# One more of four normalised tiles on ScalarE in the feed-forward and first spectral stages

## The edit

`ACT_TILES` says how many of a group's four tiles ACT normalises; DVE takes the others. It becomes a pair, indexed by the group's parity j. In FFN1 and FFN2 it goes from 2 to (2, 3), in SPEC1 from 2 to (3, 3); LIN keeps 3. POOL also waits for ACT's normalisation in the first two batches of the softmax stage.

```diff
-        ACT_TILES = {FFN1: 2, LIN: 3, FFN2: 2, SPEC1: 2}
+        ACT_TILES = {FFN1: (2, 3), LIN: (3, 3), FFN2: (2, 3), SPEC1: (3, 3)}
...
-                if w == GT and above_0(n - 1):
+                if (w == GT or isinstance(n, int) and n < SOFT + 2) and above_0(n - 1):
                     pool.wait_ge(xn_act_ready, count(n - 1))
...
-                return lambda g, j: normalise(g + phase * G, lambda t: xg(g, t, 1), GT - ACT_TILES[phase], j)
+                return lambda g, j: normalise(g + phase * G, lambda t: xg(g, t, 1), GT - ACT_TILES[phase][j], j)
...
-                    for t in range(GT - ACT_TILES[phase], GT):
+                    for t in range(GT - ACT_TILES[phase][j], GT):
                         last = nc.scalar.activation(xn[:, j, t * D:(t + 1) * D], xg(g, t, 1), ACT.Identity,
                                                     bias=shift[:, j, t:t + 1], scale=rstd[:, j, t:t + 1])
```

## What the kernel has to compute

```python
def _layernorm(x, axis=-1, eps=1e-05):
    m = jnp.mean(x, axis=axis, keepdims=True)
    v = jnp.var(x, axis=axis, keepdims=True)
    return (x - m) / jnp.sqrt(v + eps)
...
x = x + 0.5 * _L0_ffn_ref(_layernorm(x))     # tanh(x @ W1 @ W2 @ W3 + bias)      stage FFN1
x = x + _L0_attn_ref(_layernorm(x))          # linear attention, 16 heads          stage LIN
x = x + 0.5 * _L0_ffn_ref(_layernorm(x))     #                                     stage FFN2
x = x + 0.5 * _L1_ffn_ref(_layernorm(x))     # real(ifft(fft(x) @ w)) + bias       stage SPEC1
x = x + _L1_attn_ref(_layernorm(x))          # causal softmax attention, 16 heads
x = x + 0.5 * _L1_ffn_ref(_layernorm(x))     # spectral product again
```

## Where the time went without the edit

| what | value |
|---|---|
| median of 3 runs | 1247.25 us (1246.82 to 1247.5) |
| profiled execution, its own time | 1245.56 us |
| its span | 1243.5 us |
| busy in the span | PE 95%, DVE 83%, ACT 80%, POOL 50% |
| mean granted TensorE clock | 0.992 of full speed |
| 187.0 to 191.7 us (FFN2), 4.70 us long | DVE busy 4.61, ACT 3.90, PE 3.52, POOL 3.71 us |
| 228 to 233 us (SPEC1), 5.00 us long | DVE busy 4.91, ACT 3.01, PE 3.62, POOL 3.21 us |

### Its profile

The page is one execution under the profiler, slowest core; times in us unless marked ns, Lnnn a source line. Parts: engine busy times, 40 slices in busy tenths (PEclk is TensorE's granted clock), DMA queues, the critical chain, the costliest instruction groups (busy, mean ns, idle before and its releaser), DMA issues.

```text
span 1243.5 us, 38272 instructions
## 1 busy us (share of the span) xinstructions
PE 1179.7 (95%) x10772; PEld 1027.9 (83%) x10772; DVE 1034.5 (83%) x4904; ACT 995.3 (80%) x3457; POOL 627.1 (50%) x963
## 2 busy tenths in 40 slices
PE   6699977789999999999999999999999999999996
PEld 5589866678888888888888888888888888888885
DVE  7888879978888888888888888888888888888884
ACT  5776748678888888888888888888888888888883
POOL 6644348644444555445554444555545544444443
PEclk9899989999999999999999999999999999999998
DMA  7000000000000000000000000000000000000000
GB/s 231 0 2 0 1 1 1 1 2 2 3 10 0 8 0 8 0 8 0 8 0 8 0 8 0 8 0 8 0 8 0 8 0 8 0 8 0 9 2 18
DMA packets 15243, 11.93 MB, mean 10 GB/s; under 512 B 788, under 2 KB 13400, under 8 KB 15192
## 3 DMA queue, kind: packets, MB, share of 16 engines
q1 hardware_dynamic: 15040, 11.32, 3.1%
q10 hardware_dynamic: 152, 0.00, 0.0%
HBM read 7.13 MB, written 4.19 MB: 9 GB/s over the span
## 4 chain that ended last, share of the span: by engine, by line
PE 83%; DVE 6%; issue 4%; ACT 4%; POOL 1%; SPq 1%; DMA 0%; ACTq 0%; DVEq 0%; POOLq 0%
PE ps L1148 15%; PE ps L1131 13%; PE ps L1157 10%; PE ps L1117 7%; PE ps L1100 7%; PE ps L1113 6%; PE ps L1102 5%; PE ps L1101 5%; PE ps L1139 2%; PE ps L1137 2%; PE ps L1138 2%; PE ps L984 2%; ACT xn L751 1%; PE ps L1001 1%; PE ps L1171 1%
## 5 line engine op out<-in xcount | busy, mean ns | idle before, releaser
L850 ACT ACTIVATE pr<-ps,neg_max 128x128 f32<-128x128 f32 (+1 forms) x1024 | 424.9, 429 | 111.3 <-DVE neg_max L562 111.3
L359 POOL TENSOR_TENSOR pr<-pr,rinv 128x256 f32<-128x256 f32 x256 | 157.9, 617 | 487.3 <-DVE rinv L570 487.3
L562 DVE CUSTOM_DVE_ANT_0 ps<-ps,mask 128x128 f32<-128x128 f32 (+1 forms) x1024 | 329.6, 390 | 0.6 <-issue 0.3
L361 POOL TENSOR_TENSOR pr<-pr,rinv 128x512 f32<-128x512 f32 x256 | 266.6, 1042 | 0.0
L577 DVE COPY pT<-ps 128x512 f32<-128x512 f32 x256 | 176.3, 689 | 63.5 <-PE ps L1131 62.7
L850 ACT ACTIVATION_READ_ACCUMULATOR pr<-ps,neg_max 128x1 f32 x1024 | 216.2, 211 | 0.0
L1131 PE MATMUL ps<-ident,pr 128*128 128x128 f32 x1536 | 210.4, 273 | 2.5 <-POOL pr L361 1.2
L1131 PEld LDWEIGHTS ps<-ident,pr 128*128 128x128 f32 x1536 | 179.6, 141 | 21.5 <-POOL pr L361 2.6
L1148 PE MATMUL ps<-pT,space 128*64 128x256 f32 (+1 forms) x2048 | 194.9, 332 | 0.8 <-ACT pT L859 0.5
L1148 PEld LDWEIGHTS ps<-pT,space 128*64 128x64 f32 x2048 | 126.8, 136 | 55.5 <-ACT pT L859 0.7
L1100 PE MATMUL ps<-x_hi,wqk_hi 128*128 128x256 f32 x512 | 167.9, 328 | 1.6 <-DVE x_lo L536 1.1
(11 more groups left out here) (171 smaller groups left out, 2640.7 us busy)
## 6 DMA issues: line engine op xcount, KB each, us to landing
out<-x_all SPq DMA_DIRECT2D x16, 256.0 KB, 2.3
x_all<-L_attn_x SPq DMA_DIRECT2D x2, 512.0 KB, 6.1
x_all<-L_attn_x SPq DMA_DIRECT2D x2, 256.0 KB, 3.0
space<-L_attn_Q SPq DMA_DIRECT2D x1, 512.0 KB, 5.1
space<-L_attn_K SPq DMA_DIRECT2D x1, 512.0 KB, 6.2
space<-L_attn_V SPq DMA_DIRECT2D x1, 512.0 KB, 7.1
space<-L_attn_W SPq DMA_DIRECT2D x1, 512.0 KB, 7.8
dft_s<-dft SPq DMA_DIRECT2D x1, 192.0 KB, 2.7
```

The source lines that it names most:

```text
L359: nc.gpsimd.tensor_tensor(pr[:, buf, :, 0, :], pr[:, buf, :, 0, :], r[:, :, 0:1].to_broadcast([P, 2, P]), ALU.mult)
L361: nc.gpsimd.tensor_tensor(pr[:, buf, :, 1:3, :].rearrange("p h b k -> p h (b k)"), pr[:, buf, :, 1:3, :].rearrange("p h b k -> p h (b k)") ...
L562: last = nc.vector.tensor_tensor_reduce(o, o, mask[:, T - w:T], -1.0, -MASKED, ALU.add, ALU.min, neg_max[:, j, 2 * h + qt:2 * h + qt + 1])
L850: last = nc.scalar.activation(dst, ps[:, BANK_S + 2 * j + h, qt * P:qt * P + w], ACT.Exp, bias=neg_max[:, j, at:at + 1], scale=-1.0, accum ...
```

## On the chip

Change in run time: +0.82%.

The changed kernel takes 1257.2 us (median of 4 runs, 1255.08 to 1258.24), the kernel before 1247.03 us in the same comparison. The ratio is 1.0082 (95% interval 1.0067 to 1.0097): about 10.2 us slower. The profiled execution took 1255.08 us with a span of 1253.0 us.

The account below looks back on a forecast made before the run. It took a TensorE-ACT loop, nearly level with a full DVE, as the bound. Feed-forward +3 to +6 us and spectral +5 to +6.3, less a fifth, gave +6.5 to +10; +9 on 1247.25 made 1256.5 us, range 1250 to 1262.

Parts of the forecast that it names:

- a serial loop ran level with a full DVE before: Steady feed-forward stages: DVE full, 4.61 of 4.70 us; TensorE and ACT in turn need 4.67 us per two groups.
- taking a tile off DVE shortens nothing while the loop is longer: Changed groups: DVE sheds about 0.25 us per tile, but this saves no time once ACT's loop is the longer.
- The price of a tile in the loop: TensorE-ACT chain: three tiles cost 1.24 us, two 0.79 us, so +0.45 us per changed group.
- The time of a pair: Two groups against 4.67 us before: 4.89 to 5.12 us in feed-forward stages, 5.34 to 5.57 us in first spectral stage.
- a step of 2.22 us: Feed-forward stages: one turn from transpose to next transpose, at 200.02 and 202.24, takes 2.22 us with no gap.
- A fifth taken off the summed loss: Stage changes around 41 to 54 and 209 to 220 us run on DVE, so a fifth comes off the loss.
- the count of pairs: Pairs of groups that pay: about 13 in feed-forward stages, not hidden behind input load or stage change; about 7 spectral.
- the sum of +6.5 to +10 us: Whole kernel: loss in feed-forward and first spectral stages together, after the reduction for stage changes; +9 us was taken.
- The way to the other side: If the loop has slack, 32 changed groups give back 0.25 us each, near 1241 us; faster by over 0.2%: 0.10.

## Afterwards

### Why the prediction was right

The main cause of the 10.2 us (1247.03 to 1257.2 us, ratio 1.0082) is a serial loop between TensorE and ACT. In each turn ACT first copies a group's transpose out and only then normalises its tiles of the next group, and TensorE cannot transpose that next group before. The change puts a third tile into this loop. With the tiles left on ACT and only ACT's two steps exchanged, so that the loop is broken, the kernel took 1240.88 us against 1246.35 us for the kernel before on that chip.

- **That a serial loop ran level with a full DVE before: right.** With the exchange and two tiles on each engine the kernel took 1243.86 us (ratio 0.9982). A pair of groups went from 4.67 us to 4.57, then limited by DVE (busy 8.97 of 9.14 us). The loop set the time and DVE followed 0.1 us a pair behind.
- **That taking a tile off DVE shortens nothing while the loop is longer: right.** At a turn of SPEC1 in the changed kernel (transpose at 233.68 us) DVE's tile lay ready 3.37 us before the transpose, ACT's three only 0.10 us before it. A small copy added on ACT in the loop, with DVE's work unchanged, cost 6.7 us, close to 32 times the 0.20 us by which it delays ACT. DVE's saving shows only with the loop broken, as 3.0 us (1243.86 to 1240.88). In the Trainium skill, "Perfetto Trace Analysis", section "Optimizing Scalar/DVE Operations", it says that where DVE is saturated offloading some work to Scalar may make sense. This case agrees only with the loop broken; with it in place the same offload lost 10.2 us.
- **The price of a tile in the loop, +0.45 us: too large.** It was taken as the difference of two pieces of the chain, 1.24 us for three tiles in the linear-attention stage and 0.79 us for two, which lie in different surroundings. The step measured in place is 0.38 us (0.88 to 1.26 us for ACT's tiles). 32 x 0.38 = 12.2 us is the upper bound of the loss. The same section of "Perfetto Trace Analysis" in the Trainium skill says that the fixed data-access part of an instruction looks about twice as long in the profile as it keeps the engine busy, since the write acknowledgement overlaps with the next instruction. The trace agrees in kind: one tile is recorded with 0.48 us, two with 0.88, three with 1.26, so the records of single instructions overstate what one more costs.
- **The time of a pair: right in the steady part.** Forecast were 4.89 to 5.12 us in the feed-forward stages and 5.34 to 5.57 us in the spectral one; measured were 5.05 and 5.44 us. The lower ends came from a step of 2.22 us. Such steps stand only in the first and last groups of a stage, outside the program loop; the pairs there went from 4.44 us to 4.82 and 5.20 us, below the forecast by what the tile was priced too high.
- **A fifth taken off the summed loss, because the stage changes run on DVE: this step failed.** It held at the first stage change and not at the second. After FFN1 DVE is the last: at 47.58 us in the kernel before its tiles ended 0.05 us before the transpose (46.93 + 0.60 = 47.53), and the stretch from FFN1's twelfth to its sixteenth group did not grow (13.71 us before, 13.23 after). These groups had already been left out of the count of pairs, so the deduction took them off twice. A row of the chain and one of the timeline of the kernel before:

```profile
46.93 0.60 DVE xn L455 x2
...
47.58 1.12 PE L984 MATMUL ps<-ident,xn 128*128 128x128 f32 x4 [4.06 <-DVE xn L455]
```

From FFN2 to SPEC1 nothing is hidden: in both kernels ACT's tiles end 0.10 us before each transpose there, the fifteen steps from SPEC1's first to its sixteenth transpose grew by 5.77 us = 15 x 0.385, and the seam itself grew by 0.39 us. With the third tile in the feed-forward stages alone the kernel lost 3.9 us (forecast +3 to +6 before the deduction), with it in SPEC1 alone 6.8 us (forecast +5 to +6.3). The chain of the kernel before runs over DVE at this second stage change although DVE's tiles were ready 1.5 us or more before the transposes. The deduction and the too large tile partly cancelled: with 0.38 us a tile and nothing taken off, the same count of pairs gives 13 x 0.38 + 7 x 0.77 = 10.3 us. That +9 us lay so near 10.2 is in part luck; the sum of +6.5 to +10 us just missed it.

- **The way to the other side, 1241 us through slack in the loop: did not happen,** since there was no slack. The kernel gets to that time (1240.88 us) once slack is made by changing the order, but partly for another reason: 2.5 us come from the loop itself.
- **Not foreseen:** 1.1 us of the two spans' difference lies behind the changed stages. In the changed kernel ACT once stands idle for 2.16 us in the last stages, and TensorE for 1.49 us behind it. In the same pass of the softmax loop TensorE stands for 1.45 us in the changed kernel with ACT's steps exchanged, for 1.15 and 1.12 us in the two kernels with the extra copy, each time behind the same copy on ACT, and for 1.25 and 1.22 us, there behind DVE, in the kernels that have the third tile in the feed-forward stages alone or in SPEC1 alone. It does not in the kernel before, with either order. What decides it was not tried, and stays open; so does what GpSimd's new wait costs by itself.

That DVE was starved by GpSimd, as the names of the waits suggest, is refuted by the times: at the turn of SPEC1 named above DVE's tile lay ready 3.37 us before the transpose, and in all of SPEC1 at least 2.28 us before. That ACT has too much work is refuted for the order as it was: with the exchange all engines have the same work and a pair in SPEC1 takes 4.06 us instead of 5.44, and the extra copy costs 6.7 us ahead of the signal and 0.9 us behind it.

### What to carry to other kernels

Before work is moved from a full engine to one with idle time, look at what that idle time waits for. If the idle engine waits for a partner that in turn waits for it, the moved work lengthens a loop, and its idle share is no room. Then first exchange the steps so that the signal the partner needs is sent before waiting for the partner's next result; here the same move of tiles went from +10.2 us to -5.5 us by that alone. (The same exchange without any tile moved gave 2.5 us.) To price one more instruction, use the difference between n and n + 1 of them in the same place, not one instruction's record.

### What the runs showed that was not expected

- A 128x128 float32 tile costs ACT 0.38 us more as an ACTIVATE with per-partition scale and bias, but a plain copy of the same size only 0.20 us (records of 0.48 and 0.30 us). So a copy as a stand-in for a tile was too light by almost half.
- The name given to a wait can be wrong steadily: in the changed kernel 45 of TensorE's waits before its transposes, 51.1 us, are put down to DVE, against 10 waits and 13.2 us before, although at a turn of SPEC1 put down to DVE its tile of that group had ended 3.37 us earlier and ACT's 0.10 us earlier. Which engine is late is found by counting which instruction belongs to which group.
- Once the loop is gone the third tile pays only where ACT has room: 16 tiles gave back 4.05 us in SPEC1 (32.76 to 28.71 us), the 8 in FFN2 nothing (35.05 to 35.15 us), where ACT is then busy for all of 8.05 us over four groups.
